# Relative attention on Trainium2: the output written in another order, multiplied earlier, and the GpSimd gates taken out

**Trace summary.** The page is one execution under the profiler, slowest core; times in us unless marked ns, Lnnn a source line. Parts: engine busy times, 40 slices in busy tenths (PEclk is TensorE's granted clock), DMA queues, the critical chain, the costliest instruction groups (busy, mean ns, idle before and its releaser), DMA issues. The chain is left out here.

```text
span 1628.7 us, 36836 instructions
## 1 busy us (share of the span) xinstructions
PE 1351.0 (83%) x11495; PEld 775.6 (48%) x11495; DVE 1305.7 (80%) x2722; ACT 947.3 (58%) x1857; POOL 921.4 (57%) x1203
## 2 busy tenths in 40 slices
PE   4888888888988988886698987489899899997936
PEld 3466656655665656654366665123332333332316
DVE  3799899998999898996788888387777877777834
ACT  2676767776767767773244444157666666665631
POOL 2788988888898989896455555211221231231635
PEclk9899999999999999997699999599999999999978
DMA  5667766565666656564000000411011111101001
GB/s 153 136 152 144 146 145 145 129 154 134 147 145 144 144 139 148 131 147 100 1 1 1 0 0 0 150 48 37 29 35 34 35 32 30 40 27 32 25 8 33
DMA packets 401554, 133.51 MB, mean 82 GB/s; under 512 B 362156, under 2 KB 389793, under 8 KB 401377
## 3 DMA queue, kind: packets, MB, share of 16 engines
q1 hardware_dynamic: 398144, 128.41, 33.2%
q10 hardware_dynamic: 1824, 3.15, 0.6%
q0 software_dynamic: 1536, 1.34, 0.3%
HBM read 37.14 MB, written 13.15 MB: 31 GB/s over the span
## 5 line engine op out<-in xcount | busy, mean ns | idle before, releaser
L565 ACT ACTIVATE prob<-score_ps,nmax 128x512 f32<-128x512 f32 (+3 forms) x512 | 264.8, 525 | 202.7 <-DVE nmax L606 201.9
L1577 DVE TENSOR_REDUCE a_nm<-a_s 128x1 f16<-128x512 f32 x512 | 324.5, 687 | 52.8 <-PE a_s L1349 51.9
L1503 ACT ACTIVATE a_pt<-a_st 128x1024 f32<-128x1024 f32 x256 | 260.7, 1021 | 121.8 <-PE a_st L1367 118.7
L618 DVE SCALAR_TENSOR_TENSOR p<-prob,p 128x1280 f16<-128x1280 f32 x128 | 214.4, 1675 | 44.8 <-ACT p L574 44.8
L1349 PE MATMUL a_s<-a_kop,a_qop 128*128 128x512 f16 x512 | 198.1, 388 | 58.8 <-DVE a_nm L1577 42.3
L606 DVE TENSOR_REDUCE nmax<-score_ps 128x1 f32<-128x512 f32 (+3 forms) x512 | 217.9, 480 | 18.1 <-PE score_ps L486 15.9
L708 POOL TENSOR_TENSOR k_l<-k,k_h 64x512 f16<-64x512 f32 x130 | 191.5, 1473 | 10.9
L483 PE MATMUL score_ps<-k_h,q_h 128*128 128x512 f16 (+3 forms) x512 | 156.5, 306 | 48.5 <-ACT prob L565 28.9
L130 POOL TENSOR_TENSOR gate<-mhalf 128x1 f32<-128x1 f32 (+1 forms) x284 | 85.8, 302 | 190.5 <-ACT k L586 64.4
L708 POOL TENSOR_TENSOR q_l<-q,q_h 128x512 f16<-128x512 f32 x130 | 183.0, 1408 | 10.8
L574 ACT ACTIVATE p<-prob 128x1280 f16<-128x1280 f32 x128 | 162.6, 1271 | 8.5
(11 more groups left out here) (328 smaller groups left out, 3319.2 us busy)
## 6 DMA issues: line engine op xcount, KB each, us to landing
r_bc<-r_parts SPq DMA_DIRECT2D x128, 128.0 KB, 2.8
a_qop<-q_parts SPq DMA_DIRECT2D x32, 128.0 KB
a_kop<-k_parts SPq DMA_DIRECT2D x128, 24.0 KB
x_tok<-in_L_attn_input_dram SPq DMA_DIRECT2D x4, 512.0 KB, 12.4
pt<-p SPq DMA_TRANSPOSE x128, 4.1
r_parts<-rsum SPq DMA_DIRECT2D x128, 2.0 KB, 2.2
e_w<-in_L_ffn_w_dram SPq DMA_DIRECT2D x1, 2048.0 KB, 8.4
q_parts<-a_q_h SPq DMA_DIRECT2D x16, 128.0 KB
```

Source lines behind the costliest of these rows:

```text
L565: ins = nc.scalar.activation(prob[h][:, P_OFF[c]:P_OFF[c] + w], score_ps[u][:, col:col + w], ACT.Exp, bias=nmax[h][:, c:c + 1], accum_out= ...
L618: nc.vector.scalar_tensor_tensor(p16[h][k][:, 1, :], prob[h][:, :], P_SCALE, p16[h][k][:, 0, :], ALU.mult, ALU.subtract).then_inc(p_lo[h], 1)
L1503: nc.scalar.activation(pt[kc % 2][r][:, :, :], st_ps[r][:, :, :], ACT.Exp, scale=1.0 / SC).then_inc(exp_done[r], 1)
L1577: nc.vector.tensor_reduce(nm[g % 2][:, c, hh:hh + 1], s_ps[c % 2][:, :], AX.X, ALU.max, negate=True).then_inc(max_done[c % 2], 1)
```

**Old kernel.**

| what | value |
|---|---|
| median of the runs | 1633.0 us |
| profiled execution, its span | 1630.46 us, 1628.7 us |
| 100 to 680 us, all in this attention: probability remainder, L618 | 1676 ns each, 105 of them |
| same stretch: product with the reciprocals, L632 | 1056 ns each, 52 of them |
| same stretch: evacuation of q from PSUM, L624 | 738 ns each |
| same stretch: VectorE waits at L618 for ScalarE | 36.4 us in 46 waits |
| same stretch: TensorE waits at L483 for GpSimd | 11.3 us in 12 waits |
| same stretch: gates on GpSimd, L130 | 416 ns each on 128 partitions, 191 ns on 64, 105 of each |
| 300 to 500 us: TensorE, VectorE, ScalarE, GpSimd busy | 172.21, 183.64, 139.58, 173.22 us |

**Computes.**

```python
w = qkv * (3.0 * x * h * n) ** (-0.25)
q, k, v = jnp.einsum('bsx,xAnh->Abnsh', input, w)
q = q + q_bias[:, None, :]
a = jnp.einsum('bnqh,bnkh->bnqk', q, k) * h ** (-0.5)
emb = jnp.einsum('sf,fnh->nsh', sins, positional * FREQS ** (-0.5))
pos_scores = jnp.einsum('bnqh,nvh->bnqv', q, emb) * h ** (-0.5)
a = a + relative_causal(pos_scores)
a = jax.nn.softmax(jnp.where(mask, a, NEG_INF), axis=-1)
o = jnp.einsum('bnqk,bnkh->bqnh', a, v).reshape(b, s, n * h)
out = o @ (out_kernel * (fan_in * fan_out) ** (-0.25)) + out_bias
x = _layernorm(x + out)
# then: a top-2 mixture of experts, a second attention, a capacity-limited mixture of experts
```

**Change tried.**

`o32` has the shape (128 partitions, 128 queries, 4 chunks): VectorE reads the reciprocals and writes the output contiguously, and reads PSUM with a step of 128 elements; TensorE reads each 128x128 block of the output with a step of 4 elements as the stationary operand. In VectorE's body the product `normalise(n - 2)` stands ahead of `low(0, n)`. On GpSimd the one-element gate ahead of each split is replaced by an increment of a semaphore.

```diff
-        o32 = sb("o32", [P, S], F32)
+        o32 = sb("o32", [P, P, QC], F32)
...
-                    mm = nc.tensor.matmul(out_ps[:, cs], o32[:, cs], w, start=False, stop=(end and c == QC - 1), skip_group_check=True)
+                    mm = nc.tensor.matmul(out_ps[:, cs], o32[:, :, c], w, start=False, stop=(end and c == QC - 1), skip_group_check=True)
...
-                nc.vector.tensor_tensor(o32[:, :].rearrange("p (c q) -> p c q", q=P), pv_ps[:, :].rearrange("p (c q) -> p c q", q=P),
-                                        r_bc[k][:, :].rearrange("p (q c) -> p c q", c=QC), ALU.mult).then_inc(o_done, 1)
+                nc.vector.tensor_tensor(o32[:, :, :], pv_ps[:, :].rearrange("p (c q) -> p q c", q=P),
+                                        r_bc[k][:, :].rearrange("p (q c) -> p q c", c=QC), ALU.mult).then_inc(o_done, 1)
...
                 reciprocals(0, n, k)
-                low(0, n, k)
                 if later(n, 2):
                     normalise(n - 2, k)
+                low(0, n, k)
                 maxima(1, n)
...
-            def split(rows, src, hi, lo, chain_n):
-                pool_gate(nc, m, rows)
+            def split(src, hi, lo, chain_n):
+                pool.sem_inc(pool_steps, 1)
                 nc.gpsimd.affine_select(out=hi, in_=src, compare_op=ALU.is_ge, fill=0.0, base=0,
                                         pattern=[[1, S]], channel_multiplier=0).then_inc(pool_steps, 1)
                 pool.wait_ge(pool_steps, chain_n)
...
-                split(slice(0, P), q32[h][:, :], q_h[h][:, :], q_l[h][:, :], 4 * n + 2 + 2 * h).then_inc(q_split[h], 1)
+                split(q32[h][:, :], q_h[h][:, :], q_l[h][:, :], 8 * n + 4 + 4 * h).then_inc(q_split[h], 1)
...
-                split(r, k32[r, :], m.k_h[h][r, :], m.k_l[h][r, :], 4 * n + 1 + 2 * h).then_inc(k_split[h], 1)
+                split(k32[r, :], m.k_h[h][r, :], m.k_l[h][r, :], 8 * n + 2 + 4 * h).then_inc(k_split[h], 1)
```

**Forecast.** The prediction took VectorE's chain and GpSimd's list together to bound a body, no engine filling it alone. Shorter product, removed gates and earlier scores summed to 0.42 us a body, 26 us over 62 bodies: 1633 to 1607 us, range 1592 to 1628.

**Effect.** Change in run time: -0.46%.

The changed kernel took 1623.0 us (median of 6 runs, 1619.41 to 1627.47) against 1631.7 us for the one before (6 runs); the ratio is 0.9954, 95% interval 0.9942 to 0.9965. It is faster by 8.6 us, a third of the 26 us that were forecast. The profiled execution took 1622.89 us, its span is 1621.2 us.

What follows compares the result with a forecast made beforehand.

Steps and rivals of the forecast that it cites:

- the 26 us that were forecast: Whole kernel: 0.42 us saved per body over 62 bodies, taking the time from 1633 to 1607 us.
- No single engine fills a body alone: In a body of 10.8 us no engine is busy throughout; VectorE stands idle twice, once for 0.77 us.
- two chains, VectorE's and GpSimd's: Both VectorE's chain and GpSimd's list have to shorten for a body to shorten; summed to 0.3 to 0.6 us a body.
- Direction: Whole kernel: faster, chance 0.83; within 0.2%, chance 0.07; slower, chance 0.10.
- The product with the reciprocals would fall from 1.05 towards 0.74 us: On VectorE, reading the reciprocals contiguously shortens the product towards the q evacuation's time, 0.3 us on the path.
- Multiplying earlier gains almost nothing by itself in a looped body until the scores start earlier: On VectorE, the product's input completes at about 357.9 us, just when the 0.77 us hole ends at 357.99.
- Four gates at 0.13 us, 0.5 us a body less an increment's cost that had no number: On GpSimd, each gate puts 0.13 us between its start and the select's; removing four saves 0.5 us less the increments.
- 0.42 us a body times 62 bodies: Likeliest saving per body, applied to 62 bodies: 26 us, so 1607 us.
- the filled hole: VectorE's 0.77 us idle for ScalarE's high part ahead of the head 0 remainder, where the product moves in.
- A slower weight load would be absorbed by TensorE's slack: On TensorE, the output product starts earlier and has 0.94 us of slack before the scores to absorb slower strided loads.
- The way to the slower side that the forecast named, a product three times as long: On TensorE, strided stationary reads add 2.3 us to the output product, 0.5 us a body; about 1660 us; slower, chance 0.10.

**Why the time fell, and why by a third of the forecast.**

**The main cause.** GpSimd's four splits a body set the pace of the looped bodies, before and after. The kernel before had GpSimd without a longer pause than 0.17 us over a whole body (gate, select and subtraction for q and k of two heads):

```profile
350.23 0.61 POOL L705 TENSOR_SCALAR_AFFINE_SELECT q_h<-q 128x512 f16<-128x512 f32 x1
...
355.22 2.28 POOL L708 TENSOR_TENSOR q_l<-q,q_h 128x512 f16<-128x512 f32 x1
357.64 0.19 POOL L130 TENSOR_TENSOR gate<-mhalf 64x1 f32<-64x1 f32 x1
357.78 0.60 POOL L705 TENSOR_SCALAR_AFFINE_SELECT k_h<-k 64x512 f16<-64x512 f32 x1
358.47 2.28 POOL L708 TENSOR_TENSOR k_l<-k,k_h 64x512 f16<-64x512 f32 x1
```

The same select comes again at 361.05 us, 10.82 us after the first line, and that is the body's length. In the changed kernel GpSimd has no gap there but 0.16 or 0.26 us ahead of each select, and 10.45 us pass from a select to the same select a body later, again the body's length. Halving the columns of k that it splits (so leaving part of the computation out) brought looped bodies to 9.95 us and the time from 1623.0 to 1588.2 us. With the gates put back and all else as changed, those bodies were back at 10.7 to 10.8 us and the kernel took 1635.5 us. So in these bodies only what shortens GpSimd's list counts, and the change took no more than 0.36 to 0.47 us out of it, in three of the four looped bodies: 0.19 to 0.29 us went with the gates alone, and the rest came with VectorE's new order, 0.17 to 0.19 us. That order counts by way of GpSimd. With the product behind the remainder, the remainder runs beside GpSimd's subtraction for k, which takes 2.27 us instead of 1.15; with the product ahead, it meets the select of q, which takes 1.56 us instead of 0.61, and the two together are 0.17 us shorter.

**"No single engine fills a body alone": wrong.** The forecast started from this and priced two chains, VectorE's and GpSimd's. GpSimd fills the body, as its lines above show; its busy share of 87% only hides this behind VectorE's 92%.

**Direction: right.** Faster was forecast, and the ratio is 0.9954 (0.9942 to 0.9965). 1623.0 us also lies within 1592 to 1628 us, but the gain is 8.6 us and not 26.

**The product with the reciprocals would fall from 1.05 towards 0.74 us: right, to 0.684 us, but it was not on the path.** Reading PSUM with a step of 128 elements cost it nothing to be seen: the remainder of v, which reads PSUM contiguously, takes 676 ns. The forecast put this 0.3 us on the path. In a looped body VectorE instead waits 0.74 to 0.82 us ahead of the product, for TensorE's product with the values, whose scores wait for GpSimd. With the gates out and VectorE's order as before, looped bodies took 10.54 and 10.62 us with the long product and 10.55 and 10.63 us with the short one. The forecast summed this saving and the gates', where they lie on rings of which only the longer counts. Outside the looped bodies the short product may earn something: a run with the new order, contiguous weight loads and a product of 1.055 us took 87.5 us for a sequence at full clock instead of 87.0, all of it in the bodies from 2 to 4.

**Multiplying earlier gains almost nothing by itself in a looped body until the scores start earlier: right with the gates in, incomplete elsewhere.** The wait for ScalarE (36.4 us in 580) went and one of 24.9 us for TensorE came, and with layout and order changed but the gates left in, looped bodies stayed at 10.7 to 10.8 us. But with the gates out and only the old order put back the kernel took 1629.6 us, 6.6 us more than the changed one. A sequence took 88.8 instead of 87.0 us. Of this, 0.86 us sits in the body where bias and layer norm take VectorE's time, 13.95 us with the old order and 13.09 with the new one, and three looped bodies are 0.17 to 0.19 us longer each. Another part, some 0.8 us by an estimate, is the lower clock: the body from 0 to 1 took 11.4 us at 0.85 of full clock, and 10.58 us at full clock in the run with nothing but the gates taken out. The forecast saw neither.

**Four gates at 0.13 us, 0.5 us a body less an increment's cost that had no number: about 0.3 us.** From the end of one GpSimd instruction to the next select passed 0.28 and 0.30 us with a gate, now 0.16 and 0.26, so some 0.3 us a body; with the gates alone taken out looped bodies gained 0.19 to 0.29. In the first bodies of a sequence of the kernel before, a gate that met VectorE's remainder took 1.24 us instead of 0.19; without the gate it is the select behind it that takes 1.56 us instead of 0.61. That part of the gate's mean of 416 ns was not saved but moved.

**0.42 us a body times 62 bodies: the step that failed.** It spread the gain of a looped body over all of them. The three looped bodies from 4 to 7 did gain 0.36 to 0.47 us, though by other parts than forecast, so that 0.42 hit them in part by luck. At full clock a sequence of eight fell from 88.6 to 87.0 us, 0.2 us a body. The bodies around the layer norm gave nothing:

- from 1 to 2, 10.79 to 11.83 us. VectorE does the layer norm's statistics here and has no pause before or after the change. Its two remainders took 1.47 us each before and 2.19 and 2.05 us after, 1.3 us more, while the product gave back 0.37. From 2 to 3 this was won back, 10.70 to 9.55 us.
- from 3 to 4, 10.82 to 11.14 us. In body 2 GpSimd also does the layer norm's power (1.45 + 1.01 us), before the change too; its next splits come late, and VectorE, now ahead, waits for scores. The changed kernel's timelines of GpSimd, TensorE and VectorE show the chain:

```profile
342.81 1.45 POOL L136 TENSOR_TENSOR ln_ve<-ln_mv,ln_eps 128x4 f32<-128x4 f32 x1
344.33 1.01 POOL L137 TENSOR_TENSOR ln_rstd<-ln_ve,mhalf 128x4 f32<-128x4 f32 x1
...
346.00 2.27 POOL L708 TENSOR_TENSOR k_l<-k,k_h 64x512 f16<-64x512 f32 x1
348.53 0.61 POOL L705 TENSOR_SCALAR_AFFINE_SELECT q_h<-q 128x512 f16<-128x512 f32 x1 [0.26 <-POOL k_l L708]
349.23 1.16 POOL L708 TENSOR_TENSOR q_l<-q,q_h 128x512 f16<-128x512 f32 x1
```

```profile
350.44 0.39 PE L483 MATMUL score_ps<-k_h,q_h 128*128 128x512 f16 x1 [1.02 <-POOL q_l L708]
```

```profile
351.35 1.85 DVE L606 TENSOR_REDUCE nmax<-score_ps 128x1 f32<-128x512 f32 x4 [1.24 <-PE score_ps L486]
```

- from 7 to 0, 13.15 to 13.09 us. The bias and the layer norm's apply on VectorE took 3.7 us instead of 2.95, with GpSimd's splits beside them, and the remainder behind the product 2.19 us instead of 1.69. These 1.3 us took back what the product (0.37 us) and the filled hole (0.88 us) had saved.

**Clock.** The traced execution's mean granted clock fell from 0.953 to 0.946. One of the places, as the busy times of four stretches of the changed kernel show (columns: stretch, length, busy TensorE, its weight loads, VectorE, ScalarE, GpSimd, then granted clock, DMA share and GB/s):

```profile
401.30:403.40 2.10, 2.10 (x9) 1.94 (x8) 1.84 (x2) 0.71 (x2) 1.84 (x2) 1.00 1.25 286
403.40:404.90 1.50, 0.04 (x1) 0.00 (x0) 1.50 (x5) 1.11 (x3) 1.38 (x2) 0.99 0.27 49
404.90:408.30 3.40, 3.38 (x15) 1.92 (x16) 2.08 (x4) 3.09 (x9) 2.85 (x4) 0.50 0.93 223
408.30:411.30 3.00, 3.00 (x37) 2.17 (x37) 3.00 (x7) 2.46 (x8) 1.31 (x3) 1.00 0.16 47
```

TensorE stands idle from 403.4 us on, then its clock is at 0.50 of full speed (1.2 GHz) for 3.4 us, then full again (2.4 GHz). That sequence took 87.6 us instead of 87.0, another with two such stretches 88.2, so 1.8 us between them, and the first sequence had one too. The kernel before had one in this attention that cost 0.3 us. So the clock explains little of the missing 17 us. The wait there:

```profile
404.92 0.61 PE L483 MATMUL score_ps<-k_h,q_h 128*128 128x512 f16 x1 [1.48 <-POOL q_l L708]
```

Six sequences have a wait of 1.48 us at this place, and behind two of them the clock fell to 0.50: here, where the matmul takes 0.61 instead of 0.39 us, and behind the one that ends at 230.26 us. So the wait may go before a dip but does not decide it; what does stays open. The Trainium skill (TensorE: Matmul & The Clock Gate, Part 1) describes a gate with these two levels, set by how busy TensorE has been recently; the trace agrees in the two levels.

**A slower weight load would be absorbed by TensorE's slack: right.** The loads rose from 194 to 327 ns and the output product from 1.15 to 1.92 us, yet TensorE still waits 0.33 us for GpSimd in a looped body. With contiguous loads the wait was 0.77 to 1.20 us, and the looped bodies of a sequence at full clock kept 10.45, 10.35 and 10.44 us. The way to the slower side that the forecast named, a product three times as long, did not come: it is 1.7 times as long.

**What each part earned.** Measured against the kernel before, with the length of a sequence that had full clock in the traced execution (88.6 us before):

| what is in | ratio (95% interval) | sequence at full clock |
|---|---|---|
| gates out | 0.9989 (0.9977 to 1.0001) | 88.1 us |
| layout and order | 1.0019 (1.0008 to 1.0031) | 88.5 us |
| gates out and layout | 0.9983 (0.9973 to 0.9993) | none had it |
| gates out and order, product at 1.055 us | 1.0007 (0.9993 to 1.0021) | 87.5 us |
| all | 0.9954 (0.9942 to 0.9965) | 87.0 us |
| all, GpSimd with half of k | 0.9731 (0.9711 to 0.9752) | 82.4 us |

No part or pair has a ratio below 0.998. At full clock the parts do earn something, and less with the gates in. In whole times the lower clock hides it: in the traced executions it fell in five to seven of the eight sequences of the first four rows (the end of the last one left aside), in three of the changed kernel and in one of the kernel before. Why it falls more often in some kernels stays open. The fourth row stores the output with a step, so that its weight loads are contiguous; it is no pure subset of the change. The layout alone and the order alone were not run.

**What to carry to other kernels.**

Before adding the savings of several engines, look in the timeline for the engine whose list has no gap over a whole turn of the loop, even if its busy share is below another's: here GpSimd at 87% against VectorE's 92%. Such an engine's list grows and shrinks with what another engine runs beside it, so a new order elsewhere can shorten it. A saving elsewhere becomes a wait. And take the gain body by body: those that carry extra work (a layer norm, a bias) have another limit than the looped ones, and a saving there can come back as a collision.

**What was not expected of the hardware.**

- VectorE's and GpSimd's instructions stretch each other. GpSimd's subtraction took 1.15 us, or 2.27 to 2.43 us when VectorE's remainder (two inputs, none from PSUM) ran beside it; its select 0.61 or 1.56 us. VectorE's remainder took 1.46 or 2.19 us, its bias addition 0.67 or 1.50 us. The Trainium skill (SBUF — State Buffer, section "Who interferes with whom") says that a VectorE instruction with two SBUF inputs contends with a GpSimd instruction that reads SBUF, and that the one that comes second waits; the trace agrees, with these pairs of durations.
- The same product of 128x512 32-bit values took 684 ns with a step of 512 bytes on the PSUM read and everything else contiguous, 1056 ns with a step of 16 bytes on the SBUF read, and 1055 ns with a step of 512 bytes on both the PSUM read and the SBUF store. The Trainium skill (SBUF — State Buffer, section Specifications (TRN2)) has 16-byte lines, with a penalty for each access that crosses into a new one; the rows agree in direction.
- Loading a 128x128 32-bit stationary block with a step of 16 bytes took 327 ns against 194 ns contiguous.
- Taking work off TensorE did not make the kernel faster: with contiguous loads (and the product on VectorE at 1.055 us) it took 1632.5 us, and the granted clock dropped to 0.86 over one body in six of eight sequences.
